# A block sum carried through the projection: 32 more columns in W_proj, and one matmul a tile back to tokens

## The diff under test

W_proj gets 32 further columns: W_proj times the fc2 block matrix, less the mean of fc2. A matmul of the projection then yields 384 + 32 columns, the last being the projection's part of the centred, fc2-weighted block sum. They are made on the chip by a new side turn "m" at step 11 (nine matmuls of 32 columns), after three VectorE operations at step 7. x's part of the same sum is made by GpSimd in seven operations per tile, at steps 57, 59, ..., 71. The centring, the weighing and the block sum behind the loop go away; VectorE scales the 32 columns into a high and a low half (z_hi, z_lo). Four more projection shares go into the drain (steps 99 to 106), so that all tiles have heads 0 to 7 done when the loop ends. For six of eight tiles the last head is stored into attn_t by DMA and the last projection is one matmul of 128 rows; the first two keep the matmul by o_s. On the way back p2 stands as a 128x384 block matrix: one matmul of 384 columns a tile, added to y by VectorE. Loads grow: w_proj_t (590 KB), fc2_blocks (49 KB), p2_blocks (197 KB instead of 6 KB).

```diff
+X_BLOCKS_AT = tuple(range(57, 57 + 2 * TT, 2))
+    ("m", 0, 0, (11,))
+    ("proj", 2, 0, (99, 100)), ("proj", 2, 1, (101, 102)), ("proj", 2, 2, (103, 104)), ("proj", 2, 3, (105, 106)),
-PROJECT_AT, TURN_AT, BACK_AT = (2, 5), (1, 3, 6, 9, 12, 14), (10, 16, 22)
+PROJECT_AT, TURN_AT, BACK_AT = (0, 1, 4), (3, 5, 8, 11, 14, 17), (12, 18)
 # GpSimd, in the loop
+            def x_part(t):
+                if t == 0:
+                    wait_taken(pool, "logit", GROUPS - 1, NC - 1)
+                    pool.wait_ge(centred_ok, 2)
+                z = y[:, t, DIM:WIDE]
+                x_step(pool.tensor_tensor(x_blocks, y[:, t, 0:DIM].rearrange("p (j i) -> p j i", i=KIN),
+                                          f2_s[:, :].unsqueeze(1).broadcast_to([P, KRON, KIN]), ALU.mult))
+                x_step(pool.tensor_tensor(x_halves, x_blocks[:, :, 0:6], x_blocks[:, :, 6:12], ALU.add))
+                x_step(pool.tensor_tensor(x_thirds, x_halves[:, :, 0:3], x_halves[:, :, 3:6], ALU.add))
+                x_step(pool.tensor_tensor(x_pair, x_thirds[:, :, 0], x_thirds[:, :, 1], ALU.add))
+                x_step(pool.tensor_tensor(z, x_pair, x_thirds[:, :, 2], ALU.add))
+                x_step(pool.tensor_tensor(mean_part[:, t:t + 1], x_stats_s[:, t, 6:7], f2_sum[:, :], ALU.mult))
+                pool.tensor_tensor(z, z, mean_part[:, t:t + 1].broadcast_to([P, KRON]), ALU.subtract).then_inc(x_part_ok, 1)
...
+                if s in X_BLOCKS_AT:
+                    x_part(X_BLOCKS_AT.index(s))
 # TensorE: the new side turn, the last projection, the way back
+                elif what == "m":
+                    for d in range(KC):
+                        for k in range(KC):
+                            mm = pe.matmul(side_ps[:, d * KRON:(d + 1) * KRON], w_proj_t_raw[:, k, d * P:(d + 1) * P],
+                                           f2_blocks[:, k, :], start=(k == 0), stop=(k == KC - 1))
...
+                if t >= BY_HAND:
+                    pe.wait_ge(last_attn[t * P // AV_W], 16)
+                    pe.matmul(here, attn_t[:, KC - 1, tok], wproj[:, KC - 1, :], start=True, stop=True).then_inc(pj_mm, 1)
+                    return
...
-                    mm = pe.matmul(ps[:, E_BANKS[c % 2], i * KRON:(i + 1) * KRON], mlp_part[:, c % 2, i * P:(i + 1) * P],
-                                   sum4[:, :], start=True, stop=True)
+                    pe.matmul(ps[:, TILE_BANKS[t % len(TILE_BANKS)], 0:DIM], mlp_part[:, c % 2, i * P:(i + 1) * P],
+                              p2_s[:, :], start=True, stop=True).then_inc(e_mm, 1)
 # VectorE, behind the loop
-                if t >= 2:
-                    scale_z(t - 2)
-                if t % 2 == 0 and t >= 4:
-                    rest_of_z((t - 4) // 2)
+                if t >= 1:
+                    z_hi(t - 1)
                 dve.wait_ge(y_ok, t + 1)
-                mark(dve.bn_stats(y_stats_s[:, t, 0:6], y[:, t, :]))
+                mark(dve.bn_stats(y_stats_s[:, t, 0:6], y[:, t, 0:DIM]))
+                if t >= 1:
+                    z_lo(t - 1)
...
-                if t >= 1:
-                    add_blocks(t - 1)
```

More of the change, by code:

```diff
@@ L51 @@
 TILE_BANKS = (0, 1, 2)
-Z_BANK, H_BANKS, P_BANK, E_BANKS = 4, (5, 6, 7), 3, (2, 0)
-PAIRS, HIDDEN = FB // 2, 8
+Z_BANK, H_BANKS, P_BANK = 4, (5, 6, 7), 3
+PAIRS, HIDDEN = FB // 2, 12
+WIDE = DIM + KRON
+BY_HAND = 2
 DRAIN = TILES - LAG
@@ L92 @@
 SPLIT_FROM = {("q", 2): 48, ("k", 2): 52}
-CENTRE, TAKE_Z, TAKE_MLP = (1, 3, 6, 9), (3, 9, 14), (8, 14, 20)
-PROJECT_AT, TURN_AT, BACK_AT = (2, 5), (1, 3, 6, 9, 12, 14), (10, 16, 22)
+TAKE_Z, TAKE_MLP = (4, 10, 16), (9, 15, 21)
+PROJECT_AT, TURN_AT, BACK_AT = (0, 1, 4), (3, 5, 8, 11, 14, 17), (12, 18)
+OUT_AT = {8: (0, 1, 2), 14: (3, 4, 5), 20: (6, 7, 8), 22: (9,), 23: (10,)}
 STEPS = TILES + LAG + AV_LAG + 2
@@ L126, in shares, with share_of @@
     return [(g, t) for what, g, t, _ in SIDE if what == "proj"]
+def share_of(g):
+    return ((0,), (0, 1), (1,))[g]
 def side_bank(turn):
@@ L165, in metaformer_layer @@
         wqkv = sb("wqkv", [P, KC, 3 * DIM])
-        wproj = sb("wproj", [P, KC, DIM])
+        wproj = sb("wproj", [P, KC, WIDE])
         gpb = sb("gpb", [P, GROUPS, HG * GP_NUM])
         fc1_s = sb("fc1_s", [P, FF], F32R)
-        w_last = sb("w_last", [P, DIM])
+        w_last = sb("w_last", [P, WIDE])
         f2_s = sb("f2_s", [P, KIN])
         p1_s = sb("p1_s", [P, FB, KRON])
-        p2_s = sb("p2_s", [P, KIN])
+        p2_s = sb("p2_s", [P, DIM])
+        f2_blocks, f2_sum, f2_mean = sb("f2_blocks", [P, KC, KRON]), sb("f2_sum", [P, 1]), sb("f2_mean", [P, 1])
         ident = sb("ident", [P, P])
@@ L176, in metaformer_layer @@
         eps1, eps2 = sb("eps1", [P, 1]), sb("eps2", [P, 1])
-        y = sb("y", [P, TT, DIM])
+        y = sb("y", [P, TT, WIDE])
         xn_t = sb("xn_t", [P, KC, TOK])
@@ L186, in metaformer_layer @@
         z_s = sb("z_s", [P, CHUNKS, CW], F32R)
[L188 removed]
+        mean_part = sb("mean_part", [P, TT])
         q_src, kg_src = sb("q_src", [P, TOK]), sb("kg_src", [P, TOK])
@@ L219, in metaformer_layer @@
         hidden_s = attn_flat[:, 0:HIDDEN * CH].rearrange("p (f n) -> p f n", n=CH)
[L220 to L224, removed]
+        w_proj_t_raw = attn_flat[:, TT * DIM + FF:TT * DIM + FF + KC * DIM].rearrange("p (k d) -> p k d", d=DIM)
+        z4 = g_hi[:, :].rearrange("p (t r j) -> p t r j", r=P // KRON, j=KRON)
+        x_blocks = q_src[:, 0:DIM].rearrange("p (j i) -> p j i", i=KIN)
+        x_halves = q_src[:, DIM:DIM + 6 * KRON].rearrange("p (j i) -> p j i", i=6)
+        x_thirds = q_src[:, DIM + 6 * KRON:DIM + 9 * KRON].rearrange("p (j i) -> p j i", i=3)
+        x_pair = q_src[:, DIM + 9 * KRON:DIM + 10 * KRON]
+        part_s = q_src[:, 0:2 * WIDE].rearrange("p (i c) -> p i c", c=WIDE)
         mlp_part = o_s
@@ L234, in metaformer_layer @@
         qk0_in, qkv_in, gp_in, weights_in, t_in = sem("qk0_in"), sem("qkv_in"), sem("gp_in"), sem("weights_in"), sem("t_in")
+        last_attn = [sem(f"last_attn{c}") for c in range(AV_PARTS)]
+        fc1_in, last_in, centred_ok, x_part_ok, x_part_step = (
+            sem("fc1_in"), sem("last_in"), sem("centred_ok"), sem("x_part_ok"), sem("x_part_step"))
         ident_ok, const_ok = sem("ident_ok"), sem("const_ok")
@@ L256, in metaformer_layer @@
         part_ok = sem("part_ok")
[L257 to L262, removed]
+        pj_mm, y_ok, y_stat, y_var_ok, y_rstd_ok = (
+            sem("pj_mm"), sem("y_ok"), sem("y_stat"), sem("y_var_ok"), sem("y_rstd_ok"))
+        z_hi_ok, z4_ok, z_mm, z_ok = sem("z_hi_ok"), sem("z4_ok"), sem("z_mm"), sem("z_ok")
+        h_mm, h_ok, p_mm, p_ev, e_mm = sem("h_mm"), sem("h_ok"), sem("p_mm"), sem("p_ev"), sem("e_mm")
+        out_ok = sem("out_ok")
         stored = sem("stored")
@@ L287, in _ @@
             for i in range(TT // 2):
-                sp.dma_start(y[:, 2 * i:2 * i + 2, :],
+                sp.dma_start(y[:, 2 * i:2 * i + 2, 0:DIM],
                              x_t[2 * i:2 * i + 2].rearrange("t p c -> p t c")).then_inc(x_loaded[i], 16)
             sp.dma_start(tpar[:, 0:1], t_param).then_inc(t_in, 16)
-            sp.dma_start(fc1_raw, fc1).then_inc(weights_in, 16)
+            sp.dma_start(fc1_raw, fc1).then_inc(fc1_in, 16)
             sp.dma_start(wqkv[:, :, P:DIM], w_qkv[:, :, P:DIM]).then_inc(qkv_in, 16)
             sp.dma_start(wqkv[:, :, DIM + P:3 * DIM], w_qkv[:, :, DIM + P:3 * DIM]).then_inc(qkv_in, 16)
-            for dst, src in ((wproj[:, :, :], w_proj), (w_last[:, :], w_proj_last), (f2_s[:, :], fc2), (p1_s[:, :, :], p1), (p2_s[:, :], p2)):
+            for dst, src in ((f2_s[:, :], fc2), (f2_blocks[:, :, :], fc2_blocks), (w_proj_t_raw, w_proj_t),
+                             (wproj[:, :, 0:DIM], w_proj), (w_last[:, 0:DIM], w_proj_last), (p1_s[:, :, :], p1),
+                             (p2_s[:, :], p2_blocks)):
                 sp.dma_start(dst, src).then_inc(weights_in, 16)
@@ L345, in load_attn, with load_last @@
                 sp.wait_ge(av_ev, hd + 1)
+                for c in range(BY_HAND * P // AV_W if hd == HEADS - 1 else 0, AV_PARTS):
+                    sp.dma_start(attn_t[rows_of(hd), hd // HG, c * AV_W:(c + 1) * AV_W],
+                                 o_s[HEAD_DIM * c:HEAD_DIM * (c + 1), hd % 2, :]).then_inc(last_attn[c] if hd == HEADS - 1 else attn_in[hd % 2], 16)
+            def load_last(_):
+                wait_taken(sp, "m", 0, 0)
                 for c in range(AV_PARTS):
-                    sp.dma_start(attn_t[rows_of(hd), hd // HG, c * AV_W:(c + 1) * AV_W],
-                                 o_s[HEAD_DIM * c:HEAD_DIM * (c + 1), hd % 2, :]).then_inc(attn_in[hd % 2], 16)
+                    sp.dma_start(w_last[HEAD_DIM * c:HEAD_DIM * (c + 1), DIM:WIDE],
+                                 wproj[P - HEAD_DIM:P, KC - 1, DIM:WIDE]).then_inc(last_in, 16)
             sp.wait_ge(qk0_hi, 2 * NC - 1)
@@ L379, in store @@
             def store(a, b):
```

(154 more changed lines are left out.)

39 lines of the change are left out of this document (9 added, 30 removed).

## What the kernel has to compute

```
x = x + attention(ln(x)) @ W_proj
t = x
t = t + gelu(ln(t) @ kron(c_fc_1, c_fc_2).T) @ kron(c_proj_1, c_proj_2).T
# c_fc_1: 1536x32, c_fc_2: 1x12, c_proj_1: 32x1536, c_proj_2: 12x1
```

## Baseline

| what | before |
|---|---|
| time, median of 3 runs (slowest core) | 357.57 us (357.24 to 358.0) |
| span of the profiled execution, its slowest core | 355.4 us; the cores lie between 343.1 and 355.4 us |
| mean granted TensorE clock, core 2 (355.4 us) / core 3 (343.1 us) | 0.961 / 0.998 |
| busy: TensorE, VectorE, ScalarE, GpSimd | 93%, 79%, 72%, 43% |
| chain that ended last | TensorE 81%, VectorE 7%, ScalarE 5% |
| end of the last values matmul of the loop | 307.72 us |

### Profiler output for the unedited kernel

The page is one execution under the profiler, slowest core; times in us unless marked ns, Lnnn a source line. Parts: engine busy times, 40 slices in busy tenths (PEclk is TensorE's granted clock), DMA queues, the critical chain, the costliest instruction groups (busy, mean ns, idle before and its releaser), DMA issues.

```text
span 355.4 us, 6062 instructions; the slowest of 8 cores (343.1 to 355.4 us)
## 1 busy us (share of the span) xinstructions
PE 332.2 (93%) x1996; PEld 202.4 (57%) x1996; DVE 282.2 (79%) x512; ACT 256.7 (72%) x401; POOL 154.1 (43%) x322
## 2 busy tenths in 40 slices
PE   0799989999999999999999999999999999899993
PEld 0666866566665666666555656555665544335451
DVE  2846698999889988889999899999999777476343
ACT  1243599888889888887887988899888856434482
POOL 3660502445444622337454354354434454264263
PEclk9999699999999999999999999999999999995597
DMA  6937743041046340700526135070301200000013
GB/s 168 309 114 177 179 90 90 2 98 44 11 92 148 88 100 11 177 16 12 128 59 156 37 70 115 13 179 17 89 18 28 67 13 17 0 0 3 0 44 135
DMA packets 14383, 27.63 MB, mean 78 GB/s; under 512 B 3920, under 2 KB 9104, under 8 KB 14352
## 3 DMA queue, kind: packets, MB, share of 16 engines
q1 hardware_dynamic: 13408, 26.73, 31.0%
q10 hardware_dynamic: 944, 0.52, 0.6%
HBM read 5.25 MB, written 1.57 MB: 19 GB/s over the span
## 4 chain that ended last, share of the span: by engine, by line
PE 81%; DVE 7%; ACT 5%; issue 3%; DMA 3%; POOL 0%; SPq 0%; DVEq 0%; POOLq 0%; ACTq 0%
PE ps L852 16%; PE ps L884 14%; PE ps L871 12%; PE ps L833 11%; PE ps L775 5%; PE ps L783 4%; PE ps L708 3%; ACT neg_s L627 3%; DMA y<-x 3%; PE ps L942 3%; DVE attn L1115 2%; PE ps L954 2%; DVE neg_s L1104 2%; PE ps L807 2%; PE ps L921 2%
## 5 line engine op out<-in xcount | busy, mean ns | idle before, releaser
L627 ACT ACTIVATE neg_s<-neg_s,neg_max 128x1024 f32<-128x1024 f32 x96 | 110.5, 1152 | 36.6 <-DVE neg_s L1104 36.0
L1104 DVE TENSOR_SCALAR_CACHE_REDUCE neg_s<-ps 128x1024 f32<-128x1024 f32 x96 | 116.7, 1219 | 17.9 <-PE ps L833 16.2
L1115 DVE CUSTOM_DVE_ANT_0 attn<-ps,attn 128x1024 f32<-128x1024 f32 x96 | 117.0, 1218 | 10.6 <-ACT attn L611 7.5
L611 ACT ACTIVATE attn<-ps 128x1024 f32<-128x1024 f32 x96 | 97.1, 1011 | 8.2 <-PE ps L852 7.7
L471 POOL TENSOR_TENSOR crec<-csum,minus_one 128x1 f32<-128x1 f32 x96 | 52.6, 548 | 98.4 <-DVE csum L1115 98.2
L871 PE MATMUL ps<-gb_st,ga_st 96*128 96x512 f32 x192 | 70.8, 450 | 1.7 <-DVE csum L1115 1.5
L852 PE MATMUL ps<-q_st,k_st 98*128 98x512 f32 x192 | 70.6, 449 | 0.7 <-ACT attn L611 0.6
L884 PE MATMUL ps<-attn,vc 128*32 128x256 f32 x768 | 61.1, 391 | 1.3 <-POOL vc L480 1.3
L833 PE MATMUL ps<-k_st,q_st 96*128 96x512 f32 x186 | 60.8, 408 | 0.2
L852 PEld LDWEIGHTS ps<-q_st,k_st 98*128 98x128 f32 x192 | 28.7, 188 | 40.0 <-issue 25.9
L833 PEld LDWEIGHTS ps<-k_st,q_st 96*128 96x128 f32 x186 | 34.8, 192 | 8.8 <-DVE neg_s L1104 1.3
(11 more groups left out here) (108 smaller groups left out, 341.6 us busy)
## 6 DMA issues: line engine op xcount, KB each, us to landing
q_st<-q_hi SPq DMA_DIRECT2D x24, 128.0 KB, 2.3
k_st<-k_hi SPq DMA_DIRECT2D x24, 128.0 KB, 2.4
ga_st<-g_hi SPq DMA_DIRECT2D x24, 128.0 KB, 2.3
gb_st<-g_hi SPq DMA_DIRECT2D x24, 128.0 KB, 2.4
y<-x SPq DMA_DIRECT2D x4, 384.0 KB, 8.4
q_st<-q_lo SPq DMA_DIRECT2D x12, 128.0 KB, 2.4
k_st<-k_lo SPq DMA_DIRECT2D x12, 128.0 KB, 2.4
ga_st<-g_lo SPq DMA_DIRECT2D x12, 128.0 KB, 2.3
```

Source lines behind the costliest of these rows:

```text
L611: act.activation(attn[:, j % RING, :], wide(st_bank(j)), ACT.Exp).then_inc(st_exp, 1)
L627: act.activation(neg_s[:, s % COPIES, :], neg_s[:, s % COPIES, :], ACT.Exp, bias=neg_max[:, s:s + 1], scale=-1.0, accum_out=row_sum[:, s:s ...
L1104: dve.tensor_scalar(neg_s[:, s % COPIES, :], wide(s_bank(s)), -1.0, 3.4e38, ALU.mult, ALU.min, accum_out=neg_max[:, s:s + 1]).then_inc(s_m ...
L1115: dve.tensor_tensor_reduce(a, wide(gg_bank(j)), a, 1.0, 1e-8, ALU.mult, ALU.add, csum[:, j:j + 1]).then_inc(a_ok, 1)
```

## Timing with the edit

New time over old: 1.0099, so slower.

The kernel after takes 361.45 us (median of 7 runs, 359.15 to 362.79) against 357.57 us before: a ratio of 1.0099, 95% interval 1.0069 to 1.0129. It is slower by about 1%.

What follows compares the result with a forecast made beforehand. Behind the loop TensorE binds the slowest core, with waits for VectorE's series; in the drain TensorE never idles. Terms -4 + 2.8 + 0.6 + 1.5 + 2.5 = +3.4 us, shaded to 359.5 us, range 351 to 364.

Steps and rivals of the forecast that it cites:

- The wait at GpSimd: Steps 65 to 72: x parts meet GpSimd's splits, step 72's log sum comes some 4 us later, TensorE waits 2.5 us.
- The part behind the loop: From the loop's end on: fewer matmuls and a shorter VectorE series, less a dearer way back; a gain of 4 us.
- from the loop's end to the first hidden matmul: First piece behind the loop: 13.4 us before, estimated at 8 us after, a gain of 5.4.
- the strongest way to the other side: Denser tail keeps the slowest cores' clock from falling to half; time ends near 350 us; chance of faster 0.35.
- The drain: Eight matmuls of 208 columns come into a drain that TensorE fills; a cost of 2.8 us.
- the wider shares: Projection shares ahead of the drain get wider; a cost of 0.6 us.
- "m": Nine small matmuls in the fill, some 2.5 us by the 32-column row, of which 1.5 us is counted.
- The way back: Behind the loop: eight 384-column matmuls at 0.84 us, where two tiles took 0.56; less projection work pays for most.
- The shading: Whole kernel: the sum of +3.4 us was lowered to a time of 359.5 us, for slack not seen.

## Looking back

### Why the prediction was right

The prediction was slower, 359.5 us with 351 to 364; measured were 361.45 us.

**The main cause.** In the change, GpSimd makes x's part of the block sum for one tile at steps 57, 59, ..., 71, about 3.3 us each (seven operations; 186.24 to 189.52 in the first one). GpSimd takes its work in order, and the last of them stood ahead of the log sum of step 72, a 0.20 us subtraction whose result TensorE needs at once. ScalarE had the log ready at 226.07 us, GpSimd came to it at 231.19, TensorE stood still for 2.68 us in the middle of a loop in which it had no slack, and steps 72 to 80 took 25.6 to 27.6 us on the eight cores, where they had taken 20.6. Moving only that last piece one step on, behind the log sum, brought the kernel from 361.45 to 353.68 us; moving all of them to quieter steps brought 354.21; putting them alone into the kernel before cost 9.1 us.

The Trainium skill, on its page "Perfetto Trace Analysis", section "Tensor Engine Instruction (MATMUL, LD_WEIGHTS)", calls GpSimd, like VectorE and ScalarE, strict FIFO. By that rule the trace agrees: the log sum's subtraction, 0.20 us long and ready 5.1 us earlier, came out behind the whole x part.

**The wait at GpSimd, forecast at 2.5 us.** The prediction had TensorE wait for a log sum that the x part makes late. The mechanism and the step were right: the x part at 3.3 us, the last ones meeting GpSimd's splits of the group weights into a high and a low half, the log sum of step 72 late by "some 4 us" (it is 8.6 us behind the start of step 72 instead of 3.6, so 5.0 us late), TensorE waiting 2.7 us for it. The term was too small by half: the loss is 5.0 to 7.0 us over the eight cores. It left out the wait for the scaled values (1.1 us), and the clock: on six of the eight cores the granted clock fell to 0.50 within the long wait (at 229.1 us on the slowest), on the other two 0.9 us behind its end, and the same matmul takes 1.20 instead of 0.70 us. On the slowest core 6.9 us are lost, with 3.8 us of idle time where the kernel before has 0.3; the other 3.5 us are a difference, and go with the clock. All eight cores have 3.7 to 3.9 us of idle time in these steps; the two whose mean clock there is 0.93 lose 5.0 us, the four at 0.87 lose 5.4 to 5.7, and the two at 0.81 lose 6.9 to 7.0. With the last x part moved one step on, where only the wait of 1.1 us for the scaled values is left, the clock stayed at 1.00 in these steps on all cores.

The Trainium skill, page "TensorE: Matmul & The Clock Gate", section "What's actually happening", says that "the default state is throttled, and activity releases the throttle". The trace agrees in both directions: 1.00 ahead of the waits, 0.50 behind them, 1.00 again in the drain.

**The part behind the loop, forecast at -4 us.** Where the clock stays up it is that: 40.6 us before (a core at 343.1 us), 36.6 us after. Its two pieces hold there too: from the loop's end to the first hidden matmul it is 8.0 us instead of 13.4, where 8 was forecast, and from there to the end 28.6 instead of 27.2, where the dearer way back was forecast to take back 1.4 us. On the slowest cores, which the prediction was about, it is 47.7 against 39.6, so 8.1 us. The prediction named as the strongest way to the other side that the clock would not fall behind the loop. That came in part: in the profile before, three of the eight cores were at the half clock there for 14 to 17 us and the others only in their last 1.4 to 4.5 us; in the profile after, two were, for 10 us. Against the cores that keep the clock, that is 7.1 us of the 47.7 before and 3.0 us of the 39.6 after.

**The drain at 2.8, the wider shares at 0.6, "m" at 1.5.** The four projection shares in the drain, the wider columns and the new side turn measured 2.6, 0.3 and 1.2 us. For the drain's matmuls there was no slack, as said. Taking the four shares out again gave 357.76 us, level with before; so they are not free either, and behind the loop they would have cost 1.3 us at the full clock, less than the 2.7 us that they take in the drain.

**The way back (the matmul of 384 columns that brings the MLP's result to tokens) at 0.84 us a tile.** It is 0.64 us (1.29 for two) at the full clock; the last four tiles stand in one piece of 2.79 us at the end.

**The shading.** The terms gave +3.4, or 361.0 us, and 359.5 was told for slack not seen. There was none at that place. But that the sum itself was near is in part luck, for two errors cancel: the wait was 2.5 to 4.5 us too small, and the part behind the loop 4 us too pessimistic on the slowest cores.

### What to carry to other kernels

An engine at 46% of the span can still be without slack for some 45 us (41.4 us busy from 184 to 232, and no wait for another engine until the log sum is done) and set the end: before work is put on it, look at the steps where it would land, and ask what small operation behind it in its order is on the path of the engine that has no slack. Put long side work behind such an operation, not ahead of it: here one step made 7.8 us. A wait of TensorE is not priced by its length alone, if the clock falls with it.

### What the runs showed that was not expected

- A stall of 2.7 us behind one of 1.1 us took the granted clock to 0.50 in the midst of a loop in which the clock had been at 1.00 for about 190 us; one of 1.1 us alone, with the last x part moved one step on, did not, on any of eight cores. The low clock lasted differently on the cores of one execution: with the x part alone in the kernel before, steps 74 to 80 took 23.1 us on one core and 19.8 on another, against 15.4.
- GpSimd's time for an elementwise operation on two operands went by columns also at small sizes and strided reads: 1.01, 0.57, 0.35 and 0.24 us for 384, 192, 96 and 32 columns, by these four about 2.2 ns a column on top of some 0.17 us (an estimate).
